# Two units of the next batch's V made in the small PSUM banks instead of the score buffers

**Trace summary.** One profiled execution on the slowest core, in us unless ns is written; L12 is line 12 of the kernel. 1 busy time (PEld: TensorE's weight loads), 2 busy tenths in 40 slices (PEclk: granted clock), 3 DMA queues, 4 the chain that ended last, 5 costly groups with the idle time before them and its releaser, 6 DMA issues.

```text
span 3503.2 us, 43271 instructions
## 1 busy us (share of the span) xinstructions
PE 3399.1 (97%) x17224; PEld 2536.6 (72%) x17224; DVE 2000.2 (57%) x2855; ACT 1502.1 (43%) x2349; POOL 615.4 (18%) x411
## 2 busy tenths in 40 slices
PE   8999999999999999999999999999999999999989
PEld 6666886668866688666886668866787667876668
DVE  4577346763567625675356753667436683366633
ACT  1555225542265422654236531466225562255511
POOL 0124001240012300223002320033200241012300
PEclk8999999999999999999999999999999999999999
DMA  9132013220232303223032220322203122132110
GB/s 324 50 84 98 25 53 99 73 101 20 76 87 65 106 13 103 67 67 109 5 110 58 67 105 13 118 52 61 102 16 118 49 64 100 40 97 61 31 46 31
DMA packets 93654, 259.10 MB, mean 74 GB/s; under 512 B 28432, under 2 KB 38928, under 8 KB 83216
## 3 DMA queue, kind: packets, MB, share of 16 engines
q1 hardware_dynamic: 93456, 256.34, 23.6%
HBM read 191.00 MB, written 29.66 MB: 63 GB/s over the span
## 4 chain that ended last, share of the span: by engine, by line
PE 79%; DVE 9%; issue 5%; ACT 4%; DMA 2%; SPq 0%; POOL 0%; POOLq 0%; DVEq 0%; ACTq 0%
PE ops L513 17%; PE sps L550 13%; PE ops L609 11%; PE tps L596 10%; PE sps L586 10%; PE sps L513 7%; PE sps L527 5%; PE tps L513 4%; DVE nmax L1079 3%; DMA rb<-inverse_sums 2%; ACT pr L812 2%; PE sps L649 1%; PE sps L500 1%; DVE osum L1109 1%; DVE p_odd L1085 1%
## 5 line engine op out<-in xcount | busy, mean ns | idle before, releaser
L812 ACT ACTIVATE pr<-sps,nmax 128x1024 f32<-128x1024 f32 x576 | 642.7, 1116 | 677.5 <-DVE nmax L1079 374.8
L1079 DVE TENSOR_REDUCE nmax<-sps 128x1 f32<-128x1024 f32 x512 | 623.2, 1218 | 126.5 <-PE sps L586 121.2
L596 PE MATMUL tps<-idn,pr 128*128 128x128 f32 x4608 | 610.3, 273 | 31.5 <-DVE p_odd L1085 19.8
L596 PEld LDWEIGHTS tps<-idn,pr 128*128 128x128 f32 x4608 | 533.6, 140 | 130.2 <-DVE p_odd L1085 29.1
L1341 POOL TENSOR_TENSOR kq<-osum,rb 64x512 fp32r<-64x512 f32 x64 | 98.4, 1537 | 1981.7 <-DVE osum L1109 1981.2
L513 PE MATMUL sps<-kq,xn 128*128 128x512 f32 x1536 | 362.8, 393 | 0.0
L513 PEld LDWEIGHTS sps<-kq,xn 128*128 128x128 f32 x1536 | 284.8, 188 | 57.3
L513 PE MATMUL ops<-xn,wqk 128*128 128x512 f32 x1152 | 292.1, 400 | 10.5 <-DVE kb L1056 10.5
L586 PE MATMUL sps<-kb,qb 128*128 128x512 f32 x1024 | 293.1, 408 | 0.0
L586 PE MATMUL sps<-kq 128*128 128x512 f32 x1024 | 284.5, 401 | 3.6 <-ACT pr L812 1.7
L513 PE MATMUL ops<-pt,v 128*128 128x256 f32 (+1 forms) x1536 | 271.3, 337 | 0.0
(11 more groups left out here) (128 smaller groups left out, 4064.2 us busy)
## 6 DMA issues: line engine op xcount, KB each, us to landing
rb<-inverse_sums SPq DMA_DIRECT2D x144, 256.0 KB, 3.9
pt<-m_split SPq DMA_DIRECT2D x16, 2048.0 KB, 10.1
wqk<-wqk_split SPq DMA_DIRECT2D x31, 1024.0 KB, 4.8
kq<-kq SPq DMA_DIRECT2D x64, 256.0 KB, 4.2
y<-in_x SPq DMA_DIRECT2D x8, 2048.0 KB, 8.1
kb<-kb SPq DMA_DIRECT2D x64, 256.0 KB, 4.1
out_x<-y SPq DMA_DIRECT2D x64, 256.0 KB, 2.0
wp<-wp_split SPq DMA_DIRECT2D x30, 512.0 KB, 4.8
```

What stands on the lines that cost most here:

```text
L596: last = nc.tensor.transpose(tps[h][:, j * P:(j + 1) * P], pr[:, i % 2, (4 * h + j) * P:(4 * h + j + 1) * P], idn[:])
L812: nc.scalar.activation(pr[:, i % 2, :], sps[unit[0]][:], ACT.Exp, bias=nmax[:, i % 4:i % 4 + 1], accum_out=rsum[:, i // GRP % 2, i % GRP:i ...
L1079: op.tensor_reduce(out=nmax[:, i % 4:i % 4 + 1], in_=src[:], axis=AX.X, op=ALU.max, negate=True).then_inc(maxed, 1)
```

**Old kernel.**

| What | Value |
|---|---|
| Time, median of 3 runs | 3509.82 us |
| The profiled execution: its time, its span | 3505.13 us, 3503.2 us |
| Mean granted TensorE clock | 0.993 |
| PE busy | 3399.1 us (97%) |
| DVE busy | 2000.2 us (57%) |
| ACT busy | 1502.1 us (43%) |
| POOL busy | 615.4 us (18%) |
| Load of `wv_place`, 2 MB, issue to landing: min, median, max | 7.6, 8.5, 9.0 us |
| Matmul of `next_v` on `kq`, 128x512: median | 389 ns (pipelined, 8 in 2.09 us) |

**Computes.**

```python
# first block
xn = group_norm(x, gamma, beta, groups=32, eps=1e-5)
q, k, v = split(w_qkv @ xn + b_qkv)            # 8 heads of 64 channels
p = softmax(q^T k / 8)                          # per head, 1024 x 1024
x = x + w_proj @ (v p^T) + b_proj
# second block
hn = group_norm(x, gn_gamma, gn_beta, groups=32, eps=1e-6)
q, k, v = q_w hn + q_b, k_w hn + k_b, v_w hn + v_b
p = softmax(q^T k / sqrt(512))                  # one head
out = x + proj_w @ (v p^T) + proj_b
```

**Modification.** Units 0 and 3 of the next batch's V are each made in two halves of 128 x 512, one in each `ops` bank, and copied out by ScalarE in two halves. Units 1 and 2 stay in score buffers. The numbering of score buffers and banks follows, so that the projection's second half and the keys take other places; TensorE's order of work is the same. The load of the next `wqk` waits for the second half of unit 3.

```diff
@@ -41,9 +41,9 @@
 GROUPS0 = UNITS // GRP
 PRO = 2 + MT // 2
 S_LAST0 = UNITS
-S_NV = S_LAST0 + 2
-S_LAST1 = S_NV + 1
-S_K1 = S_LAST1 + 2 + MT // 2 - 1
+S_LAST1 = S_LAST0 + 2
+S_NV = S_LAST1 + 2
+S_K1 = S_NV + 2
 S_V1 = S_K1 + KT
 S_S1 = S_V1 + MT // 2
 S_K0 = S_S1 + MT
@@ -57,6 +57,7 @@
 R_BATCH = GROUPS0 + NH
 
 
+POST_GN, POST_V3, POST_PV1 = 2, 4, 6
 E_PRO = 4
 E_K1 = 8 * (PAIRS - 1)
 E_V1 = E_K1 + KT
@@ -99,7 +100,7 @@
 
 FILLS = fill_index(UNITS)
 BANK_POST = (GROUPS0, FILLS)
-BANK_BATCH = (GROUPS0 + 4, FILLS + 4)
+BANK_BATCH = (GROUPS0 + 6, FILLS + 6)
 
 
 def last_k(p):
@@ -256,7 +257,7 @@
 
         def s_unit(b, u):
 
-            left_out = [S_NV] + [S_LAST1 + 2 + n for n in range(MT // 2 - 1)] if b == B - 1 else []
+            left_out = [S_NV, S_NV + 1] if b == B - 1 else []
             return u % 2, b * (S_BATCH // 2) + (PRO // 2 + u // 2) - sum(n < u and n % 2 == u % 2 for n in left_out)
 
         def pro_unit(u):
@@ -266,7 +267,7 @@
             return s_unit(b, u)
 
         def next_v(b, n):
-            return s_unit(b, S_NV if n == 0 else S_LAST1 + 1 + n)
+            return s_unit(b, S_NV + n - 1)
 
         def bank(b, k, n):
 
@@ -280,8 +281,12 @@
 
         def post(b, u):
 
-            left_out = 2 * (b == B - 1 and u % 2 == 1)
+            left_out = 2 * (u % 2 == 1) + (u >= POST_GN) + (u >= POST_PV1) if b == B - 1 else 0
             return bank(b, u % 2, BANK_POST[u % 2] + u // 2 - left_out)
+
+        def v_bank(b, n, h):
+
+            return post(b, 1 - h if n == 0 else POST_V3 + h)
 
         def norm(b, which):
 
@@ -291,11 +296,11 @@
 
             if which == GN_FIRST:
                 return [(0, 0), (1, 0)]
-            return [fill_bank(b, u) for u in (U_MEAN, U_VAR)] if which == GN_NEXT else [post(b, i) for i in range(2)]
+            return [fill_bank(b, u) for u in (U_MEAN, U_VAR)] if which == GN_NEXT else [post(b, POST_GN + i) for i in range(2)]
 
         def pv1_bank(b, h, c):
 
-            return post(b, 2 + h * KT + c)
+            return post(b, POST_PV1 + h * KT + c)
 
         def applied(b, which):
 
@@ -464,8 +469,8 @@
                     sp.wait_ge(s_ready[proj[0]], proj[1] + 1)
                     for p in range(2):
                         sp.dma_start(wpf[p], WP_D[p]).then_inc(wp_in, 16)
-                    unit = next_v(b, MT // 2 - 1)
-                    sp.wait_ge(s_ready[unit[0]], unit[1] + 1)
+                    k, n = v_bank(b, MT // 2 - 1, 1)
+                    sp.wait_ge(o_ready[k], n + 1)
                     sp.dma_start(wqkf, WQK_D[0]).then_inc(wqk_in, 16)
                 spread_inverse(b * R_BATCH + GROUPS0, 0)
                 for c in range(KT):
@@ -528,6 +533,13 @@
                                       start=k == 0 and i == 0, stop=k == KT - 1 and i == 2)
                 if ks[-1] == KT - 1:
                     last.then_inc(s_ready[unit[0]], 1)
+
+            def next_v_half(bank, m, xs, w):
+
+                k, n = bank
+                pe.wait_ge(o_free[k], n)
+                split_mm(ops[k][:], [[xs[a][c][:, m * P:(m + 1) * P] for a in range(2)] for c in range(KT)],
+                         [[w[:, l, c, :] for l in range(2)] for c in range(KT)]).then_inc(o_ready[k], 1)
 
             def gn_matmul(b, which, i):
 
@@ -699,7 +711,8 @@
                     pe.wait_ge(wv_in, b * 16 + 32)
                     pe.wait_ge(next_lo, b * KT + KT)
                     xs, wv = (nhi, nlo), split_place(wv_place[:])
-                    next_v_part(next_v(b, 0), 0, range(KT), xs, wv)
+                    for h in range(2):
+                        next_v_half(v_bank(b, 0, h), h, xs, wv)
                 for p in (PAIRS - 2, PAIRS - 1):
                     for j in range(2):
                         last_projection(b, 1, j, p)
@@ -711,7 +724,8 @@
                 gn_matmul(b, GN_OWN, 1)
                 if not last_batch:
                     next_v_part(next_v(b, 2), 4, range(1, KT), xs, wv, take=False)
-                    next_v_part(next_v(b, 3), 6, range(KT), xs, wv)
+                    for h in range(2):
+                        next_v_half(v_bank(b, MT // 2 - 1, h), MT - 2 + h, xs, wv)
                 pe.wait_ge(m_in, b * 32 + 32)
 
                 arrival = rests(b, GN_OWN)
@@ -799,6 +813,12 @@
                 src = filled(unit)
                 nc.scalar.activation(v32[:, 2 * n:2 * n + 2, :], src[:].rearrange("p (m c) -> p m c", m=2),
                                      ACT.Identity, bias=0.0).then_inc(s_free[unit[0]], 1)
+
+            def next_v_half_out(bank, m):
+
+                k, n = bank
+                act.wait_ge(o_ready[k], n + 1)
+                nc.scalar.activation(v32[:, m, :], ops[k][:], ACT.Identity, bias=0.0).then_inc(o_free[k], 1)
 
             def filled(unit):
                 act.wait_ge(s_ready[unit[0]], unit[1] + 1)
@@ -900,13 +920,15 @@
                 nc.scalar.activation(o_of[1][0][own[1], cols], osum[own[1], :], ACT.Identity, bias=0.0).then_inc(o3_hi, 1)
 
                 if not last_batch:
-                    next_v_out(next_v(b, 0), 0)
+                    for h in range(2):
+                        next_v_half_out(v_bank(b, 0, h), h)
                     next_v_out(next_v(b, 1), 1)
                 act.wait_ge(gn_coef, norm(b, GN_OWN) + 1)
                 group_norm(y, GN_OWN)
                 if not last_batch:
                     next_v_out(next_v(b, 2), 2)
-                    next_v_out(next_v(b, 3), 3)
+                    for h in range(2):
+                        next_v_half_out(v_bank(b, MT // 2 - 1, h), MT - 2 + h)
                 for c in range(KT):
                     hi_of(kq[:, c, :], filled(s_unit(b, S_K1 + c))[:], der[:, KB1, c:c + 1], ev_hi)
                 for u in range(MT // 2):
```

**Outcome.** The kernel now needs 1.2% less time.

The changed kernel took 3467.18 us (3462.48 to 3468.21, 4 runs), beside 3509.8 us before: ratio 0.9882, 95% interval 0.9869 to 0.9895. That is 42.6 us less; the forecast was 32 us less, and the range ended at 3471.

A forecast was written before the change was run, and what follows sets the result against it. TensorE, busy for 97% of the span, was taken to bound the kernel. Waits of 22.1 + 9.2 = 31.3 us, with some 2 us of granted clock, gave 3509.8 - 32 = 3478 us, range 3471 to 3487.

The forecast's parts named there:

- ahead of the first unit of the next V: Seam between batches: TensorE's wait for a score buffer VectorE must add to y goes; 22.1 us in seven seams.
- ahead of the second block's keys: Seam, before the key units: TensorE's wait for ScalarE's copy of V unit 3 goes; 9.2 us, 1.3 us each.
- both waits vanish, and none returns: Seams between batches: the change takes off both TensorE waits, 22.1 + 9.2 = 31.3 us.
- VectorE's and the transfers' chain paces the seam: Rival, seam: 3 + 1.3 us return as waits for VectorE's remainders before the keys, 3510 us; within 0.2%: chance 0.05.
- ScalarE's copy of the third unit of V: Seam, before the keys: copy of unit 2, 1.0 us behind the normalization, is over before TensorE ends unit 3.
- the load of V's weights does not stop TensorE: Seam: wv's load takes up to 9.0 us, TensorE wants it 9.4 us after issue; little wait can return.
- the term for the granted clock: First seam: the clock fell to 0.50 after the idle stretch; without that stretch some 2 us more return.

The follow-up runs named there:

- the second four of the changed kernel: The changed kernel run once more, unaltered, against the kernel before: 3461.86 us, ratio 0.9871.

**Why the forecast had the right cause and too small a gain.**

**The main cause.** The kernel became faster because TensorE no longer stops between two batches: ahead of the first unit of the next V (22.1 us in seven seams, for a score buffer that VectorE had still to add to y) and ahead of the second block's keys (9.2 us, for ScalarE's copy of V's last unit). Both waits are absent from the trace after. With the first wait alone put back into the changed kernel, all buffers left as the change has them, the time went from 3461.9 to 3499.4 us, 37.5 of the 44.8 us that the change won on that chip (3506.6 us before).

**Right: both waits vanish, and none returns.** The fear was that VectorE's and the transfers' chain paces the seam, so that the 3 and 1.3 us would reappear ahead of the keys, at 3510 us. With the first unit alone moved the keys waited 9.2 us, exactly as before, and the kernel took 3475.2 us against 3506.6 us. In the trace after, the chain begins earlier with TensorE: from the load of V's weights (`wv_place`) to the normalization it is 29.8 us, where it was 33.2; and ScalarE's copy of the third unit of V, which the keys now need, is over 1.9 us before they begin, as forecast.

**Right: the load of V's weights does not stop TensorE.** It was feared to be up to 9.0 us under way, for a unit that wants it 9.4 us after its issue. The trace after has no wait on it, and unit 0 starts 9.3 us after the issue (751.20 to 760.51).

**Wrong: the term for the granted clock.** The step that failed is the size of what follows a stop. The forecast read the clock off one trace, where of the seven seams with V it fell to half after the stop of the first only, and put some 2 us on it. (With the 31.3 us of the waits that makes 33; the forecast took 32 and named no size for what it took off.) The trace before was one of the quicker executions: its span is 3503.2 us at a mean granted clock of 0.993, and 19 further executions of the same kernel spread from 3501.7 us at 0.994 to 3512.3 us at 0.990. The stop of about 3 us pulls the clock down in some seams and not in others: in the trace of the kernel with the last unit alone moved in all seven, in that with the wait put back in six of seven, at about 1.6 us a time (periods of 426.6 and 426.5 us with it and 425.0 us without). With 15 matmuls that do nothing but keep TensorE at work through the same wait, the clock stayed at full in all seven seams and the kernel took 3486.3 us instead of 3499.4 (on another chip): of the wait's 37.5 us about 13 are the idleness itself. The Trainium skill, page "TensorE: Matmul & The Clock Gate", Part 1 (the HAM clock gate), says that how many matmuls run at the low clock at a kernel's start varies from run to run of the same kernel. The start-ups here agree: from 20 to 30 us between 47 and 59 matmuls began in the seven traces, in the same instructions. Whether the clock falls again in mid-kernel, as in the seams at 1.00, 0.83 and 0.66 in the trace with the wait put back, is not what that sentence is about. For the kernel before, as timed, the term was at most 8 us where the forecast had 2: moving the first unit alone gave 31.5 us, of which 22.1 are the wait and some 1.4 seven restarts of the matmuls at 0.2 us. The granted clocks of the timed runs give an estimate of the same size: their mean is 0.9920 over the 19 executions before and 0.9948 over the second four of the changed kernel, and 10.6 us for 0.004 between the two ends of the 19 makes some 7 us of that, the clock of the start-up and of the last seam included.

**Missing from the sum: two smaller terms.** A stop cost more than its idle time even where the clock stayed up. Once the first unit is moved, moving the last one too shortens the time from one seam to the next by 423.26 - 421.73 = 1.5 us for a wait of 1.3 us. And the last seam, which makes no V and was left out of the sum, became 2.2 us shorter from its loads to the end (176.8 to 174.7 us). Of that 1.1 us are a shorter wait (2.3 us for 3.4), because the second projection now takes first the buffer that is freed first; the rest goes with the granted clock, 0.84 for 0.81 over 44 us.

**What the traces sum to.** Of the 42.6 us between the two traces 31.3 are the two waits, 2.2 the last seam and 3.1 the start-up; the remaining 6.0 are put down to the first seam's low clock and fourteen restarts. The start-up's instructions are those of before, and TensorE ran them at a lower granted clock for longer: the first load of V's weights came at 327.2 to 328.5 us in five traces and at 331.1 and 331.3 us in two, and from 40 to 50 us the clock was 0.63 to 0.69 in the five and 0.54 and 0.55 in the two. If it is chance which execution has which, the 3 us belong to none of the terms.

**Not additive.** Moving the last unit alone gave 6.0 us, moving the first alone 31.5, both together 44.8 (and 42.6 in the first comparison). The last unit is worth 13.3 us once the first is moved: in the traces some 10.5 us of it lie in the seven seams and 2.9 in the last one (177.1 to 174.1 us). Alone it stands in seams where the stop of 3 us is still there, and that kernel's trace has the low clock in all of them.

**What to carry to other kernels.**

An idle stop of the engine that bounds the kernel is priced at its length plus what follows it: here seven stops of some 3 us cost 37.5 us, 5.4 us each. One trace shows one outcome of that; where the executions of a kernel scatter with their mean granted clock, the cost of the stops is to be read from the spread, not from the single trace. A buffer that is taken in turn makes the next unit wait for the slowest reader two places back; a bank that is idle at that moment can take the unit even in halves; here that cost TensorE no matmul and no wait.

**What the hardware showed that was not expected.**

- After stops of equal length the granted clock fell or stayed: in the trace before none of the six later seams with V shows a fall (1.00 in the windows of all six, after 3.0 us on average), in the kernel with unit 3 alone moved all six do (0.83 over 10 us, after 3.0 us on average). What decides it stays open. The longer stop in the first seam (3.9 to 4.2 us) brought the clock down in all three traces that have it (0.76, 0.76 and 0.88 over 14 us).
- Stops of 1.3 us never brought it down. In the kernel with unit 0 alone moved the windows around the keys' wait stayed at 1.00 in all seven seams; the second and third:

```profile
784.00:800.00 16.00, 14.68 (x65) 11.90 (x64) 5.20 (x6) 5.14 (x6) 0.00 (x0) 1.00 0.18 66
1207.00:1223.00 16.00, 14.68 (x65) 11.87 (x64) 5.48 (x6) 5.14 (x6) 0.00 (x0) 1.00 0.18 66
```

- Filling the wait with 105 useless matmuls (15 in each of seven seams) made the kernel 13 us faster than waiting idle (3486.3 for 3499.4 us, on two chips).
